# One gathered tile in every second chunk fetched row by row from SyncE's queue

## The edit

`row_list` holds the 128 senders of the last tile of the second half of an odd chunk. SyncE loads it from device memory once per pair of chunks. It reads 16 senders at a time into registers and issues for each of them one DMA of 512 bytes from the projected table into one partition of `rows[1][1]`. In the body of the even chunk it issues 80 of these for the odd chunk that follows, after waiting for the buffer to be free, and in the body of the odd chunk the other 48. GpSimd leaves that tile out, in 55 of the 56 pairs (not in the last). VectorE waits for both kinds of transfer before the messages of that half. SyncE now also waits for the projected table to be stored, before the first chunk.

```diff
--- before.py
+++ after.py
@@ -32,6 +32,8 @@
 NODE_GROUPS = NODE_TILES // NG
 SHORT = NODE_TILES - NODE_GROUPS * NG
 RING = 4
+SP_ROWS = 128
+SP_FIRST = P - SP_ROWS
 
 
 LAG = 18
@@ -135,6 +137,7 @@
         left_col = [sb(f"left_col{b}", [P, V], I32) for b in range(2)]
         window_off = [sb(f"window_off{b}", [P, 1]) for b in range(2)]
         idx = [sb(f"idx{b}", [P, V], I32) for b in range(2)]
+        row_list = sb("row_list", [1, P], I32)
         one_hot = [sb(f"one_hot{b}", [P, V, WINDOW]) for b in range(2)]
         square = sb("square", [P, 3, V])
         norm2 = sb("norm2", [P, V])
@@ -224,6 +227,9 @@
         proj_saved = [sem(f"proj_saved{i}") for i in range(RING)]
         rows_loaded = [sem(f"rows_loaded{b}") for b in range(2)]
         rows_ready = sem("rows_ready")
+        list_loaded = sem("list_loaded")
+        row_gathered = sem("row_gathered")
+        rows_open = sem("rows_open")
         cast_ready = sem("cast_ready")
         edge_scalars = sem("edge_scalars")
         edge_step = sem("edge_step")
@@ -337,8 +343,28 @@
 
         block = ctx.enter_context(nc.Block())
 
+        def sp_shares(at, h, v):
+
+            return at != CHUNKS - 1 and h == 1 and v == V - 1
+
         @block.sync
         def _(sp):
+            def load_list(k):
+
+                sp.dma_start(row_list[0:1, 0:SP_ROWS], src2[bass.ds((2 * k + 1) * V + V - 1, 1), SP_FIRST:P])\
+                  .then_inc(list_loaded, 16)
+
+            def gather_rows(k, first, last):
+
+                for j in range(first, last, 16):
+                    _, nodes = nc.values_load_multi_w_load_instructions(
+                        row_list[0:1, j:j + 16], engines=[mybir.EngineType.SP], min_val=0, max_val=NODES - 1,
+                        skip_runtime_bounds_check_because="an edge's sender is a node")
+                    for i, node in enumerate(nodes):
+                        p = SP_FIRST + j + i
+                        sp.dma_start(rows[1][1][p:p + 1, HALF_V - 1, :], table[bass.ds(node, 1), :])\
+                          .then_inc(row_gathered, 16)
+
             def load_rows(k, b, at):
                 c = 2 * k + b
                 n = T + LAST_B if at == CHUNKS - 1 else V
@@ -408,10 +434,14 @@
             sp.dma_start(table[row + P:NODES, :], proj[0:LAST_NODES, 0, P:2 * P]).then_inc(proj_saved[0], 16)
 
             load_rows(0, 1, 1)
+            load_list(0)
 
             sp.dma_start(node_sum[0:NODES, :].rearrange("n f -> (n f)").rearrange("(a b) -> a b", a=P),
                          x.rearrange("n f -> (n f)").rearrange("(a b) -> a b", a=P)).then_inc(sums_started, 16)
             sp.dma_start(node_sum[NODES:NODES + P, :], zeros[:, :]).then_inc(sums_started, 16)
+
+            for ring in range(RING):
+                sp.wait_ge(proj_saved[ring], 16 * (NODE_GROUPS // RING) + (32 if ring == 0 else 0))
 
             def window_at(c):
                 first_node = sp.value_load(dst_flat[0:1, bass.ds(c * CHUNK, 1)], min_val=0, max_val=NODES - 1)
@@ -428,6 +458,16 @@
                     sp.dma_start(ln_in[b][:, :], node_sum[bass.ds((c - LAG) * P, P), :]).then_inc(ln_loaded[b], 16)
                 if has_next(at, 2):
                     load_rows(k + 1, b, None if at is None else at + 2)
+                if b == 0 and at != CHUNKS - 2:
+                    sp.wait_ge(list_loaded, 16 * (k + 1))
+                    if from_chunk(at, 2):
+                        sp.wait_ge(msg_ready, 2 * (c - 1) + 2)
+                    sp.sem_inc(rows_open, 1)
+                    gather_rows(k, 0, 80)
+                if b == 1 and at != CHUNKS - 1:
+                    gather_rows(k, 80, SP_ROWS)
+                    if at != CHUNKS - 3:
+                        load_list(k + 1)
                 sp.wait_ge(left_ready, c + 1)
                 n = T + LAST_B if at == CHUNKS - 1 else V
                 sp.dma_start(leftover[:, bass.ds(c * V, n)], left_col[b][:, 0:n]).then_inc(left_saved[b], 16)
@@ -541,6 +581,8 @@
 
                         pool.sem_inc(rows_free, 1)
                     for v in last_tiles(at, h):
+                        if b == 1 and sp_shares(at, h, v):
+                            continue
                         at_end = at == CHUNKS - 1 and h == 1 and v - HALF_V >= END_PARTS[1][0]
                         pool.indirect_dma_start(rows[b][h][:, v - h * HALF_V, :], None, table[:, :],
                                                 bass.IndirectOffsetOnAxis(ap=idx[b][:, v:v + 1], axis=0))\
@@ -1006,7 +1048,7 @@
                 c = 2 * k + b
                 dve.wait_ge(transposed, c + 1)
                 if from_chunk(at, 2):
-                    dve.wait_ge(gathered[b][1], 16 * HALF_V * k)
+                    dve.wait_ge(gathered[b][1], 16 * (HALF_V - b) * k)
                 nc.vector.tensor_copy(idx[b][:, :], row_ps[:, 0:V]).then_inc(idx_ready, 1)
                 nc.vector.tensor_scalar(r_clip[:, :], row_ps[:, 5 * V:5 * V + GROUP], 0.0, 1.0, ALU.max, ALU.min)\
                   .then_inc(clip_ready, 1)
@@ -1093,6 +1135,7 @@
                 c = 2 * k + b
                 n = 2 * c + h
                 in_parts = at == CHUNKS - 1 and h == 1
+                by_pool = HALF_V - 1 if b == 1 and h == 1 else HALF_V
                 parts = END_PARTS if in_parts else ((0, HALF_V, 1),)
                 m_blocks = msg[h][:, :, :].rearrange("p v (k f) -> p v k f", f=MUL)
                 done = 6 * n
@@ -1101,9 +1144,11 @@
                     if part == 1:
                         dve.wait_ge(end_gathered, 16 * len(range(v0, v1, stride)))
                     elif in_parts:
-                        dve.wait_ge(gathered[b][h], 16 * HALF_V * k + 16 * len(range(v0, v1, stride)))
+                        dve.wait_ge(gathered[b][h], 16 * by_pool * k + 16 * len(range(v0, v1, stride)))
                     else:
-                        dve.wait_ge(gathered[b][h], 16 * HALF_V * k + 16 * len(last_tiles(at, h)))
+                        dve.wait_ge(gathered[b][h], 16 * by_pool * k + 16 * (len(last_tiles(at, h)) - HALF_V + by_pool))
+                        if b == 1 and h == 1:
+                            dve.wait_ge(row_gathered, 16 * SP_ROWS * (k + 1))
                     dve.wait_ge(unit_ready, c + 1)
                     y = unit[b][:, :, h * HALF_V + v0:h * HALF_V + v1:stride].rearrange("p c v -> p v c")
                     xv = rows[b][h][:, tiles, MUL:FEAT].rearrange("p v (c f) -> p v c f", f=MUL)
```

## The program it belongs to

```python
xs = s @ W_up0 / sqrt(32);  xv = einsum('nmc,mk->nkc', v, W_up1) / sqrt(32)   # projected table, 12500 x 128
ss, vv = xs[senders], xv[senders]                    # the gather: 400000 rows of 512 bytes
w = mlp(radial_embedding(edge_length)).reshape(-1, 4, 32)
m0 = w[:, 0] * ss
m1 = w[:, 1][:, :, None] * ss[:, :, None] * Y1[:, None, :]
m2 = w[:, 2][:, :, None] * vv
m3 = w[:, 3] * einsum('emc,ec->em', vv, Y1) / sqrt(3)
msg = segment_sum(concat(m0, m3 | m1, m2), receivers)
x = layernorm(x + msg @ W_out / ... / 16)
```

## Baseline

| | |
|---|---|
| time, median of 3 runs | 3988.57 us (3987.92 to 3990.89) |
| profiled execution, its own time | 3986.56 us |
| its span | 3984.8 us |
| TensorE matmul busy | 3115.0 us (78%) |
| VectorE busy | 2668.8 us (67%) |
| ScalarE busy | 1534.4 us (39%) |
| GpSimd busy | 2953.5 us (74%) |
| GpSimd's waits put down to its own issue | 952.2 us |
| SyncE's queue waiting for the window's sum (line 423) | 1612.9 us |
| SyncE's queue waiting for a normed block (line 436) | 1122.3 us |
| granted TensorE clock, mean | 0.886 |
| DMA queues: GpSimd's software queue / the hardware queue of SyncE | 19.0% / 5.1% of 16 engines |

### Its profile

The page is one execution under the profiler, slowest core; times in us unless marked ns, Lnnn a source line. Parts: engine busy times, 40 slices in busy tenths (PEclk is TensorE's granted clock), DMA queues, the critical chain, the costliest instruction groups (busy, mean ns, idle before and its releaser), DMA issues. The chain is left out here.

```text
span 3984.8 us, 57568 instructions
## 1 busy us (share of the span) xinstructions
PE 3115.0 (78%) x15285; PEld 2152.8 (54%) x15508; DVE 2668.8 (67%) x6621; ACT 1534.4 (39%) x2441; POOL 2953.5 (74%) x3141
## 2 busy tenths in 40 slices
PE   6777877777778778787877777777777788787776
PEld 5555555555555555555555555555555555555554
DVE  5666666667666666766666676666676667666666
ACT  3333323443434344343334433434443433443432
POOL 3777777777777777777777777777777777777775
PEclk8988888898889888888889888988888988888988
DMA  7222222222222222222222222222222222222221
GB/s 224 57 60 60 60 59 58 64 64 63 63 63 63 62 64 63 63 64 63 62 63 63 64 63 64 62 62 63 64 64 63 63 63 62 64 63 63 64 64 52
DMA packets 253887, 263.71 MB, mean 66 GB/s; under 512 B 113469, under 2 KB 203730, under 8 KB 253730
## 3 DMA queue, kind: packets, MB, share of 16 engines
q0 software_dynamic: 100000, 205.00, 19.0%
q1 hardware_dynamic: 140944, 51.98, 5.1%
q10 hardware_dynamic: 12914, 6.40, 0.5%
HBM read 241.29 MB, written 28.21 MB: 68 GB/s over the span
## 5 line engine op out<-in xcount | busy, mean ns | idle before, releaser
L545 POOL DMA_INDIRECT rows<-projected,idx x3125 | 2948.9, 944 | 986.1 <-issue 952.2
L671 PE MATMUL w_ps<-w_diag,h 128*128 128x256 f32 x3136 | 952.9, 429 | 451.2 <-DVE msg L1131 443.4
L865 ACT ACTIVATE h<-hid_ps,bias 128x448 f32<-128x448 f32 x896 | 567.4, 633 | 896.0 <-PE hid_ps L652 445.4
L648 PE MATMUL hid_ps<-emb,w_groups 128*128 128x224 f32 x1792 | 557.1, 485 | 314.1 <-DVE emb L1050 296.9
L692 PE MATMUL win_ps<-msg,one_hot 128*64 128x256 f32 x6250 | 799.9, 388 | 0.0
L1110 DVE TENSOR_TENSOR dot<-rows,own_ps 128x1344 f32<-128x1344 f32 (+1 forms) x225 | 346.8, 1541 | 601.0 <-DMA rows<-projected,idx 600.4
L671 PEld LDWEIGHTS w_ps<-w_diag,h 128*128 128x128 f32 x3136 | 666.5, 219 | 149.6 <-issue 36.7
L648 PEld LDWEIGHTS hid_ps<-emb,w_groups 128*128 128x128 f32 x1792 | 469.5, 271 | 413.1 <-issue 348.8
L692 PEld LDWEIGHTS win_ps<-msg,one_hot 128*64 128x64 f32 x6250 | 400.4, 136 | 472.6 <-issue 326.3
L1041 DVE TENSOR_TENSOR one_hot<-iota_base,row_ps 128x1792 f32<-128x1792 f32 x112 | 226.4, 2021 | 392.3 <-PE win_ps L692 382.4
L1122 DVE TENSOR_TENSOR msg<-w_ps,rows 128x256 f32<-128x256 f32 (+1 forms) x896 | 345.2, 385 | 176.1 <-PE w_ps L671 176.1
(11 more groups left out here) (126 smaller groups left out, 2462.7 us busy)
## 6 DMA issues: line engine op xcount, KB each, us to landing
rows<-projected,idx POOLq DMA_INDIRECT x3125, 2.5
old_sum<-node_sum SPq DMA_DIRECT2D x112, 64.0 KB
node_sum<-new_sum SPq DMA_DIRECT2D x112, 64.0 KB
ln_in<-node_sum SPq DMA_DIRECT2D x98, 64.0 KB, 1.9
node_sum<-in_x SPq DMA_DIRECT2D x1, 6250.0 KB
out_nodes<-ln_out SPq DMA_DIRECT2D x97, 64.0 KB
x_ring<-in_x ACTq DMA_DIRECT2D x24, 256.0 KB, 4.4
projected<-proj SPq DMA_DIRECT2D x24, 256.0 KB, 4.4
```

Of the source, the lines that this page charges most:

```text
L545: pool.indirect_dma_start(rows[b][h][:, v - h * HALF_V, :], None, table[:, :], bass.IndirectOffsetOnAxis(ap=idx[b][:, v:v + 1], axis=0))\
L648: last = nc.tensor.matmul(bank[:, j * GROUP:(j + 1) * GROUP], w0_groups[:, q, :, :].rearrange("p s f -> p (s f)"), emb[:, :], start=True, ...
L671: last = nc.tensor.matmul(bank[:, 2 * P * j:2 * P * (j + 1)], h2[b][:, t * P:(t + 1) * P], w2_diag[:, :], start=False, stop=j == len(pairs ...
L865: nc.scalar.activation(to[:, i * HCOL:(i + 1) * HCOL], hid_ps[n % 2][:, 0:HCOL], ACT.Silu, bias=bias01[:, layer:layer + 1]).then_inc(hid_c ...
```

## A guess before measuring

SyncE's chain was to replace GpSimd's gathers as bound: 30 fixed + 56 rows + 5 list reads = 91 us a pair against 69.9, 21 us more, 55 times, 1160 us; predicted 5150 us, range 4500 to 5650.

## Timing with the edit

Slower: a run takes 34.5% more time than it did.

The kernel with the change takes 5362.84 us (median of 4 runs, 5360.34 to 5363.86) against 3988.8 us before: ratio 1.3446, 95% interval 1.3429 to 1.3462. That is 1374 us more, 25.0 us in each of the 55 pairs of chunks that the change touches. The span of the profiled execution is 5358.6 us.

The account below looks back on a forecast made before the run.

Parts of the forecast that it names:

- GpSimd bounds the kernel before, and a gather less is worth 1.25 us a pair: GpSimd's gathers, 1.25 us a tile, 69.9 us for 56; one fewer in 55 pairs gives back at most 69 us.
- A row costs SyncE 0.44 us, 56 us a pair: SyncE's 128 single-row transfers a pair, estimated at 0.44 us each from issues of at least 0.32 us: 56 us.
- The eight list reads take at least 0.62 us each, 5 us: SyncE's eight reads of the row list a pair, at least one register load of 0.62 us each: 5 us.
- About 30 us of other work and waits in a pair: Fixed loop work: 8.1 us twice around window updates, stores, 1.7 us register loads, 2 us landing, 9.8 us VectorE.
- The issues stand in SyncE's program order and the next window waits behind them: The 61 us of issues and list reads don't run in free time; the next window's save waits behind 80 rows.
- GpSimd will wait for message buffers: With SyncE's chain as the new bound, GpSimd was to wait for message buffers; no size given.
- The way to the other side: Single-row issue of 0.3 us or less with register work: 30 + 38 us fits 68.6 us, GpSimd stays bound, about 3920 us.
- The range, 4500 to 5650 us: Whole kernel: 0.35 us a row gives 4500 us; row lists read value by value give the upper end.

## Looking back

### Why the prediction was right

The forecast was 5150 us, in a range of 4500 to 5650; it came out at 5363 us against 3989 us before, slower as forecast. Its main step, that SyncE's program order becomes the bound, held; some of its terms came out close by luck. The main cause is the time that SyncE needs to issue 128 single-row transfers and read their list, in program order with everything else it does: 64 us of a pair of chunks that now lasts 95.8 us instead of 69.9 us. Shown by the runs: with the 128 transfers replaced by 8 of 16 rows, in the same places and with the same waits, the kernel took 3917.3 us instead of 5363. With all 128 sent into a tile that nobody reads, it still took 5000.0 us. With 64 in place of 128, SyncE's chain fits into the time of GpSimd's gathers, and the kernel took 3985.5 us, the same as before the change.

- **GpSimd bounds the kernel before, and a gather less is worth 1.25 us a pair.** Right. The run with 8 transfers gained 69.7 us, where 55 x 1.25 = 69 us was forecast as the most to be had.
- **A row costs SyncE 0.44 us, 56 us a pair.** Close in sum (0.416 us, 53 us), but by two errors that cancel, which is luck. The bar of a single row's issue is 0.225 us, far below the 0.357 us taken from the transfer of one value to every partition; and 0.12 us a row, in no bar at all, came on top. Had the bars of a row (0.225 + 0.037 + 0.029 = 0.29 us) been known beforehand and believed, the forecast's own sum would have been 30 + 37 + 5 = 72 us a pair, about 4100 us and a tenth of the loss. Only the spacing of starts gives the cost. The Trainium skill, *Perfetto Trace Analysis*, section "DMA Instruction — HWDGE (DVE, Sync)", says that the reported span of such a DMA begins once its semaphore waits are met, with fetch and decode before it. The trace agrees that time is missing between bars; which stage it is, no run here shows.
- **The eight list reads take at least 0.62 us each, 5 us.** The mis-sized term. A read of 16 values into registers took 1.22 us and set two rows 1.26 us further apart: 10 us a pair, 5 us more than in the sum, or 280 us of the total. The 3 us too much for the rows took back half of that. The Trainium skill, *DMA: Bandwidth & Descriptors*, section "Latency and other measured facts", gives a floor of about 600 ns for a `tensor_load`, the operation that reads a value into a register. The trace agrees with 0.62 us for one value, and has twice that for 16.
- **About 30 us of other work and waits in a pair.** Close: 95.8 - 64 = 32 us. Landing took 1.0 us instead of 2, VectorE's part 9.9 us where 9.8 was taken. Not in the sum was a gap of 3.1 us between the last transfer of an odd chunk's body and the first of the next even one; it was 0.6 us before. That the sum still came out near 30 us is in part luck.
- **The issues stand in SyncE's program order and the next window waits behind them.** Right, and this is the larger part: 18.4 of the 25.0 us a pair were lost with the rows sent into a tile that nobody reads. The chain from the last row through VectorE is the other 7.
- **GpSimd will wait for message buffers.** Wrong, without an effect on the sum. GpSimd's long waits, 1453 us, are put down to the indices of the next chunk. VectorE casts those in its own program order, behind its 1165 us of waiting for rows and 634 us for the store of the leftover list. So the buffers, which VectorE frees earlier in its order, were not what came last. The wait for that store was not in the forecast at all.
- **The way to the other side: an issue of 0.3 us or less with its register work leaves GpSimd the bound.** It didn't come, as a row took 0.416 us. The step was also mis-added: 30 + 38 us leaves out the forecast's own 5 us of list reads, and 73 us is more than the 69.9 us before. With the measured 32 us of other work and 10 us of reads, 28 us would be left for 128 rows, 0.22 us each. Even a row that needs no new address took 0.328 us, with the list read once in each body.
- **The range, 4500 to 5650 us.** Its lower end follows from 0.35 us a row. Its upper end has no sum behind it: lists read value by value, 128 reads of 0.62 us, would be 79 us a pair in place of 5, about 9200 us. Sixteen values came with one read, so that case did not arise.

### What to carry to other kernels

An engine queue with 50 us of waiting in 70 has that room only between its own in-order waits: lay out its chain for one period (fixed work + count x spacing + register loads + the consumer's part) and compare that with the period, not with its idle share. Row-by-row transfers cost 0.42 us a row on the issuing queue, while one indirect gather of 128 rows costs 1.25 us, so a whole tile moved this way pays 64 us of one queue for 1.25 us of another. If a slow queue also carries a small store that another engine waits for, and the store stands behind the long block, the block's length turns up as that engine's wait (634 us here, and 1379 us with the rows sent into the unread tile). Putting the store ahead of the block should take that wait away; no run here tried it.

### What the runs showed of the hardware

- The bar of SyncE's issue was 0.225 us for one row of 512 bytes, 0.316 us for 16 rows, and 0.33 to 0.36 us for most transfers of 128 partitions. The number of partitions isn't all of it: the load of 28 rows of senders took 0.38 us. The Trainium skill, *DMA: Bandwidth & Descriptors*, section "Why a DMA increments its semaphore by 16 and not by 1", says that a transfer from this queue takes the slowest dimension longer than one on each side and is spread over the largest number of engines, up to 16, that divides both. The profiles show packets, not engines: the hardware queue moved 14,190 packets more with the change, two for each of the 7040 rows and 55 lists. With 8 transfers of 16 rows it moved the same 155,134, which is 32 a transfer. So a single row has one packet beside its data and a transfer of 16 rows has 16, which fits one engine and 16 if that packet is each engine's signal at the end. The queue before and after:

```profile
q1 hardware_dynamic: 140944, 51.98, 5.1%
q1 hardware_dynamic: 155134, 55.64, 4.1%
```

- A transfer that needs no new address held SyncE for 0.328 us from start to start. A new register address cost 0.088 us more, of which 0.037 us is a bar.
- A gather of 64 partitions took 0.90 us, one of 128 took 0.944 us: half the rows saved 0.04 us.
- The 3.1 us gap comes at the jump back of SyncE's loop. Before, the same two transfers stood 0.6 us apart:

```profile
2027.20 0.37 SPq L444 DMA_DIRECT2D old_sum<-node_sum  x1
2028.15 0.36 SPq L428 DMA_DIRECT2D ln_in<-node_sum  x1
```

The queue that the profile's page calls "instruction" moved 292 packets after, 17 before, and 18 with the 8 transfers, where the gap was 0.6 us again. With 64 rows a pair it moved 243, and there the gap was 4.9 us (2026.34 to 2031.19) and cost nothing, as SyncE had room. So it looks like SyncE's unrolled body being loaded anew in each round, an estimated 2.5 us x 55 = 140 us of the loss. That is argued from the traces, and no run isolates it. The queue's packets after, before and with 64 rows:

```profile
q14 instruction: 292, 2.39, 0.2%
q14 instruction: 17, 0.14, 0.0%
q14 instruction: 243, 1.99, 0.2%
```

- TensorE's mean granted clock (a mix of its two levels, 1.2 and 2.4 GHz) fell from 0.886 to 0.78 as its matmuls went from 78% to 60% of the span, and was 0.885 in the run with 8 transfers, at 80%. It goes with the idle time that SyncE causes and is not the cause of the loss. The four runs with the change had 0.780 to 0.799 and took the same time within 0.1%. SyncE's 64 us of issues and reads wait for no TensorE work, and VectorE's part of the chain took 9.9 us against 9.8 before.
